# Attention scores at other places in the U products, x sums in column pieces, and two W2 loads moved ahead in their queue, in an eight-core layer kernel

**Profile.** How to read it: one execution, slowest core, us unless ns; L and a number is a source line. 1 busy time by engine, 2 the same in 40 slices (tenths; PEclk the granted TensorE clock), 3 DMA queues, 4 the chain that set the end, 5 groups by cost and what they waited for, 6 DMA issues and landing times.

```text
span 3120.2 us, 40443 instructions; the slowest of 8 cores (3101.3 to 3120.2 us)
## 1 busy us (share of the span) xinstructions
PE 3048.6 (98%) x14680; PEld 1357.6 (44%) x14976; DVE 1400.7 (45%) x2177; ACT 774.4 (25%) x979; POOL 125.5 (4%) x241
## 2 busy tenths in 40 slices
PE   7998999999999999999999999999999999999999
PEld 3453334444444444444444444444444444444444
DVE  1445665555555555576777777773111200111110
ACT  1353442333333333243343434330000000000000
POOL 3100000000000000000000000000000000000000
PEclk9999999999999999999999999999999999999999
DMA  9992468878787878478777777667999999886761
GB/s 173 203 216 61 168 215 174 169 169 163 169 167 164 174 161 176 110 191 182 204 190 202 192 200 198 190 172 228 300 286 298 288 318 276 265 263 222 257 228 68
DMA packets 320031, 628.18 MB, mean 201 GB/s; under 512 B 73824, under 2 KB 244832, under 8 KB 292576
## 3 DMA queue, kind: packets, MB, share of 16 engines
q1 hardware_dynamic: 183312, 344.02, 35.4%
q0 software_dynamic: 34128, 143.15, 28.7%
q10 hardware_dynamic: 102400, 138.42, 12.9%
HBM read 532.73 MB, written 204.47 MB: 236 GB/s over the span
## 4 chain that ended last, share of the span: by engine, by line
PE 92%; DMA 3%; issue 2%; DVE 2%; POOL 1%; ACT 1%; ACTq 0%; DVEq 0%; POOLq 0%; SPq 0%
PE ps L1244 48%; PE ps L1271 31%; PE ps L1063 6%; PE ps L1135 5%; PE ps L1193 2%; DMA t1b<-s_t 1%; DMA w2b<-w 1%; DVE xq L584 1%; DMA bs<-s_wb 0%; PE ps L1083 0%; PE ps L1167 0%; DMA wvb<-wvb_ 0%; DVE negm L706 0%; POOL wob L439 0%; POOL wvab L450 0%
## 5 line engine op out<-in xcount | busy, mean ns | idle before, releaser
L1244 PE MATMUL ps<-xq,wset 128*128 128x512 bf16 x5000 | 1145.3, 379 | 9.2 <-issue 2.2
L1271 PE MATMUL ps<-db,da 128*128 128x512 bf16 x4390 | 962.4, 379 | 4.7
L1244 PEld LDWEIGHTS ps<-xq,wset 128*128 128x128 bf16 x5120 | 493.9, 98 | 620.9 <-issue 37.9
L1271 PEld LDWEIGHTS ps<-db,da 128*128 128x128 bf16 x4480 | 438.4, 98 | 528.6
L834 DVE TENSOR_TENSOR acc<-acc,ps 128x1024 f32<-128x1024 f32 x96 | 113.4, 1218 | 851.5 <-PE ps L1271 792.5
L1244 PE MATMUL ps<-xq,raw 128*128 128x512 bf16 x2007 | 481.2, 380 | 7.7 <-ACT sil L974 4.0
L1244 PEld LDWEIGHTS ps<-xq,raw 128*128 128x128 bf16 x2048 | 197.3, 98 | 255.3 <-issue 25.1
L1135 PE MATMUL ps<-bs,xq 128*128 128x512 bf16 x877 | 200.3, 386 | 20.8 <-ACT rbuf L945 10.0
L1063 PE MATMUL ps<-wob,wvb 128*128 128x512 bf16 x873 | 196.3, 381 | 4.4 <-DMA wvb<-wvb_ 3.2
L1001 ACT ACTIVATE wst<-ps 128x1024 bf16<-128x1024 f32 x128 | 131.7, 1029 | 129.7 <-PE ps L1193 119.5
L985 ACT ACTIVATE t1ev<-ps 128x1024 bf16<-128x1024 f32 x128 | 123.9, 1022 | 146.5 <-PE ps L1193 146.5
(11 more groups left out here) (96 smaller groups left out, 1682.7 us busy)
## 6 DMA issues: line engine op xcount, KB each, us to landing
db<-s_ws SPq DMA_DIRECT2D x70, 2048.0 KB, 12.1
raw<-w POOLq DMA_DIRECT2D x64, 1024.0 KB, 11.2
s_hs<-hid SPq DMA_DIRECT2D x64, 896.0 KB, 6.8
s_ws<-wsb ACTq DMA_DIRECT2D x64, 896.0 KB, 5.6
da<-s_hs SPq DMA_DIRECT2D x56, 1024.0 KB, 14.9
w2b<-w POOLq DMA_DIRECT2D x64, 512.0 KB, 15.3
s_t<-t1ev ACTq DMA_DIRECT2D x64, 512.0 KB, 9.0
t1b<-s_t SPq DMA_DIRECT2D x128, 256.0 KB, 5.8
```

The source lines that it names most:

```text
L1244: mm = eng.matmul(bank(ubank(u, pos)), lhs[:, c * 1024 + d * 128:c * 1024 + (d + 1) * 128], xq[:, XBLK[i] * 8192 + d * 1024 + q * 512:XBLK ...
L1271: mm = eng.matmul(ps[:, PAIR[tt] * 1024 + c * 512:PAIR[tt] * 1024 + (c + 1) * 512], da[slot][:, kk * 512 + tt * 128:kk * 512 + (tt + 1) * ...
```

**Timings so far.**

- median of 3 runs: 3112.07 us
- the runs: 3111.47, 3112.07, 3313.57 us
- the profiled execution: 3121.78 us, span of its slowest core (core 0) 3120.2 us
- spans of the eight cores: 3101.3 to 3120.2 us
- granted TensorE clock, mean of a core: 0.996 to 0.998 of full speed
- busy share of the span, core 0: PE 98%, DVE 45%, ACT 25%, POOL 4%
- U stage with its scores, core 0: 274.0 to 503.2 us
- busy in 380 to 460 us: PE 70.56, DVE 51.69, ACT 35.91 of 80 us

**Task.**

```python
xn = layernorm(x)                                  # (8, 2048, 2048)
# attention: q and k of rank 64, shared by all 16 heads
qf = xn @ Wq.T; kf = xn @ Wk.T                     # (b, 2048, 64)
head_f = ones((16, 64))
attn = softmax(einsum('hr,bir,bjr->bhij', head_f, qf, kf))   # the same for every head
v = (xn @ Wv.T), split into 16 heads
attn_out = concat_heads(attn @ v) @ Wo.T
# feed-forward, H = 8192
hidden = fwht(silu(xn @ W1.T) * (xn @ W3.T))       # normalized Walsh-Hadamard over H
out = x + attn_out + hidden @ W2.T
```

**Modification.** There are three parts. The scores move to fixed places: one ahead of product 1 of each unit g from 1 to 11, and a second ahead of product 4 in units 3, 5, 7, 9 and 11; ACT now takes both copies of a unit (products 0 and 1) before it takes exponents. The last two sums of x (blocks 6 and 2) are formed in four pieces of 256 columns, in which each piece serves two units, in place of four pieces over the depth that were wanted whole. POOL issues the first two W2 loads behind the first two raw loads, ahead of the third and fourth.

```diff
--- before.py
+++ after.py
@@ -29,7 +29,7 @@
 UX = (1, 0, 4, 2, 3, 5, 6)
 UB = (0, 1, 2, 6, 3, 4, 5)
 NG = 16
-SCORE = [49 * i // 8 for i in range(16)]
+SCORE_AT = [(g, pos) for g in range(1, 12) for pos in ((1, 4) if g % 2 and g > 1 else (1,))]
 
 
 
@@ -477,12 +477,16 @@
                     eng.wait_ge(fold_full, 2 * (n - 4) + 2)
                 eng.dma_start(out=cols(w2b, n % 4, 2048), in_=w2[n]).then_inc(w2_in[n % 4], 16)
 
-            for n in range(4):
+            for n in range(2):
                 load_raw(n)
-            n1 = 0
+            for n in range(2):
+                load_w2(n)
+            for n in range(2, 4):
+                load_raw(n)
+            n1 = 2
             for u in range(NU):
                 for f in folds(u + 2):
-                    if f < NB:
+                    if f < NB and f >= n1:
                         load_w2(n1)
                         n1 += 1
                 n = 2 * (u // 4 + 2) + u % 2
@@ -570,22 +574,28 @@
                     eng.wait_ge(ln_norm, TT)
                 if blk == 4:
                     evicted(eng, ("qk", 1))
-                if blk == 6:
-                    eng.wait_ge(wb_out[0], 16 * 4)
-                    eng.wait_ge(wb_out[1], 16 * 3)
                 if blk == 1:
                     evicted(eng, ("qk", 1))
                     eng.wait_ge(xs_done, 4)
-                if blk == 2:
-                    eng.wait_ge(xs_done, 16)
-                p0, p1, op = {5: (0, 1, ALU.add), 1: (1, 3, ALU.subtract), 4: (0, 3, ALU.add),
-                              6: (2, 3, ALU.add), 2: (2, 0, ALU.subtract)}[blk]
+                p0, p1, op = {5: (0, 1, ALU.add), 1: (1, 3, ALU.subtract), 4: (0, 3, ALU.add)}[blk]
                 for d in range(0, 8, 2):
                     eng.tensor_tensor(out=xquarter(blk, d), in0=xquarter(p0, d), in1=xquarter(p1, d),
                                       op=op).then_inc(xs_done, 1)
 
             def xquarter(i, d):
                 return xq[:, i * 8192 + d * 1024:i * 8192 + (d + 2) * 1024]
+
+            def x_sums_low(c):
+                xcol = xq[:].rearrange("p (i d t) -> p i d t", i=7, d=8)
+                t = slice(c * 256, (c + 1) * 256)
+                if c == 0:
+                    eng.wait_ge(wb_out[0], 16 * 4)
+                    eng.wait_ge(wb_out[1], 16 * 3)
+                eng.tensor_tensor(out=xcol[:, 6, :, t], in0=xcol[:, 2, :, t], in1=xcol[:, 3, :, t],
+                                  op=ALU.add).then_inc(xs_done, 1)
+                eng.wait_ge(xs_done, 13 + 2 * c)
+                eng.tensor_tensor(out=xcol[:, 2, :, t], in0=xcol[:, 2, :, t], in1=xcol[:, 0, :, t],
+                                  op=ALU.subtract).then_inc(xs_done, 1)
 
             evict_wvo(0)
             evict_wvo(2)
@@ -608,8 +618,8 @@
                 if g == QK_AT + 1:
                     x_sums(1)
                     x_sums(4)
-            x_sums(6)
-            x_sums(2)
+            for c in range(4):
+                x_sums_low(c)
             wb_sums(7)
 
 
@@ -696,25 +706,30 @@
                     eng.tensor_tensor(out=o[:, 3:5, :], in0=v[:, 2:4, :], in1=v[:, 0:2, :],
                                       op=ALU.subtract).then_inc(wsum, 1)
 
-            for q in range(7 * NG):
-                g, pos = divmod(q, 7)
-                if q in SCORE:
-                    i = SCORE.index(q)
-                    eng.wait_ge(sc_full, 4 * i + 4)
-                    if i >= 2:
-                        eng.wait_ge(sc_exp, 2 * i - 2)
-                    eng.reduce_max(out=negm[:, i % 2:i % 2 + 1], in_=ps[:, 2048:4096], axis=AXX,
-                                   negate=True).then_inc(negm_done, 1)
-                if q - 4 in SCORE:
-                    softmax_end(SCORE.index(q - 4))
-                if q - 6 in SCORE and SCORE.index(q - 6) % 2 == 1:
-                    a_sums(SCORE.index(q - 6) // 2)
-                u_combine(g, pos)
-                if q == 7 * NG - 2:
+            def row_max(i):
+                eng.wait_ge(sc_full, 4 * i + 4)
+                if i >= 2:
+                    eng.wait_ge(sc_exp, 2 * i - 2)
+                eng.reduce_max(out=negm[:, i % 2:i % 2 + 1], in_=ps[:, 2048:4096], axis=AXX,
+                               negate=True).then_inc(negm_done, 1)
+
+            for g in range(NG):
+                for pos in range(7):
+                    if pos == 1 and (g - 1, 4) in SCORE_AT:
+                        softmax_end(SCORE_AT.index((g - 1, 4)))
+                    if pos == 4 and (g, 1) in SCORE_AT:
+                        softmax_end(SCORE_AT.index((g, 1)))
+                    if (g, pos) in SCORE_AT:
+                        row_max(SCORE_AT.index((g, pos)))
+                    if pos == 6:
+                        for i in range(TT):
+                            if i % 2 == 1 and SCORE_AT[i] in ((g - 1, 4), (g, 1)):
+                                a_sums(i // 2)
+                    u_combine(g, pos)
+                if g == NG - 1:
                     w_sums(0, 0)
                     w_sums(0, 1)
-                if pos == 6:
-                    u_sums(g)
+                u_sums(g)
             w_sums(0, 2)
 
             def fold_sums(n):
@@ -930,31 +945,33 @@
                 rows = cols(abuf, i % 4, T)
                 eng.activation(out=rows, in_=rows, func=AF.Copy, scale=arcp[:, i % 2:i % 2 + 1]).then_inc(a_done, 1)
 
-            for q in range(7 * NG):
-                g, pos = divmod(q, 7)
-                if q in SCORE:
-                    exponent(SCORE.index(q))
-                if q - 4 in SCORE:
-                    scale_rows(SCORE.index(q - 4))
-                if q - 8 in SCORE and SCORE.index(q - 8) % 2 == 1:
-                    store_a(SCORE.index(q - 8) // 2)
-                if pos == 0:
-                    eng.wait_ge(u_full, uf(g, 0))
-                    if g >= 1:
-                        eng.wait_ge(ucomb, ustep(g - 1, "c22"))
-                    eng.activation(out=cols(rbuf, 0, 512), in_=bank(xbank(g, 0)), func=AF.Copy).then_inc(ucopy, 1)
-                if pos == 1:
-                    eng.wait_ge(u_full, uf(g, 1))
-                    eng.activation(out=cols(rbuf, 1, 512), in_=bank(xbank(g, 1)), func=AF.Copy).then_inc(ucopy, 1)
-                if pos == 3 and g >= 1:
+            for g in range(NG):
+                eng.wait_ge(u_full, uf(g, 0))
+                if g >= 1:
+                    eng.wait_ge(ucomb, ustep(g - 1, "c22"))
+                eng.activation(out=cols(rbuf, 0, 512), in_=bank(xbank(g, 0)), func=AF.Copy).then_inc(ucopy, 1)
+                eng.wait_ge(u_full, uf(g, 1))
+                eng.activation(out=cols(rbuf, 1, 512), in_=bank(xbank(g, 1)), func=AF.Copy).then_inc(ucopy, 1)
+                if (g - 1, 4) in SCORE_AT:
+                    scale_rows(SCORE_AT.index((g - 1, 4)))
+                if (g, 1) in SCORE_AT:
+                    exponent(SCORE_AT.index((g, 1)))
+                if g >= 1:
                     store_u(g - 1)
-                if pos == 4:
-                    eng.wait_ge(ucomb, ustep(g, "w"))
-                    if g >= 1:
-                        eng.wait_ge(us_done, 4 * g)
-                    else:
-                        eng.wait_ge(wb_out[1], 16 * 5)
-                    eng.activation(out=blocks(usb)[:, 15, :], in_=bank(xbank(g, 4)), func=AF.Copy).then_inc(uc21, 1)
+                for i in range(TT):
+                    if i % 2 == 1 and SCORE_AT[i] in ((g - 2, 4), (g - 1, 1)):
+                        store_a(i // 2)
+                if (g, 4) in SCORE_AT:
+                    scale_rows(SCORE_AT.index((g, 1)))
+                    exponent(SCORE_AT.index((g, 4)))
+                eng.wait_ge(ucomb, ustep(g, "w"))
+                if g >= 1:
+                    eng.wait_ge(us_done, 4 * g)
+                else:
+                    eng.wait_ge(wb_out[1], 16 * 5)
+                eng.activation(out=blocks(usb)[:, 15, :], in_=bank(xbank(g, 4)), func=AF.Copy).then_inc(uc21, 1)
+                if (g, 1) in SCORE_AT and (g, 4) not in SCORE_AT:
+                    scale_rows(SCORE_AT.index((g, 1)))
             store_u(NG - 1)
 
             def copy_r2(u):
@@ -1110,8 +1127,8 @@
                     if pos == 2:
                         eng.wait_ge(s1_free[1], s1_tenants[1])
                         eng.wait_ge(xs_done, 12)
-                    if pos == 3:
-                        eng.wait_ge(xs_done, 20)
+                if hf == 0 and i % 2 == 0 and pos == 3:
+                    eng.wait_ge(xs_done, 14 + i)
                 if g == 8:
                     eng.wait_ge(wb_in[pos], 16)
                 if g >= 1:
@@ -1167,10 +1184,11 @@
                                 mm = eng.matmul(ps[:, b * 1024 + o * 512:b * 1024 + (o + 1) * 512], cols(wqkb, d, 128),
                                                 xq[:, c:c + 512], start=(d == 0), stop=(d == DT - 1))
                         mm.then_inc(s1_full, 1)
-            for q in range(7 * NG):
-                if q in SCORE:
```

(7 more changed lines are left out.)

**Estimate beforehand.** The prediction took TensorE (98% busy) to bound the kernel and summed its terms as -5 - 3.5 + 10 - 4 = -2.5 us, forecasting 3110 us, with 3102 to 3118 us in 8 of 10 cases.

**After the run.** Slower: a run takes 1.0% more time than it did.

The changed kernel is slower: 1.0102 times the kernel before, 95% interval 1.0073 to 1.0131. It took 3141.66, 3143.48 and 3145.36 us, against 3111.47 and 3112.07 us before; the medians over all runs, 3196.49 and 3172.22 us, are lifted by runs in which one die had a lower clock, and the ratio leaves these out. The profiled execution has a span of 3143.5 us on its slowest core, core 2; the other cores have 3128.3 to 3142.0 us.

A forecast was written before the change was run, and what follows sets the result against it.

The forecast's parts named there:

- the mechanism ahead of the second scores: Doubled units: the row maximum on VectorE starts 2 to 3 us late, and PE waits as long ahead of product 4.
- its cost, 10 us: Doubled units: five waits ahead of product 4, of which unit 7's vanishes; about 10 us lost.
- the wait in unit 7: Doubled unit 7: of the five waits ahead of product 4, this one vanishes in the reload of bs.
- its way to the slower side: Doubled units: a_sums await the previous pair's late store; VectorE falls a further 2 to 3 us behind in each; 3121 us.
- the gain at the start, 5 us: Start of U's stage: waits of 2.2 and 6.1 us go, a 3 us combine wait comes; gain about 5 us.
- the small waits of units 1 to 11, 3.5 us: Units 1 to 11: four copy and combine waits mostly go, part handed to the bs reload's DMA wait; gain about 3.5 us.
- the step to the W1 products, 4 us: Transition after U's stage: the W2 wait (3.7 us) and 0.5 us for the first raw sums go; 4 us gained.

**Why the prediction was wrong: the loss was priced as idle time only, and the chain through the stores was left out of the sum.**

The forecast was 3110 us, from four terms: 5 us gained at the start of U's stage, 3.5 us of small waits gained, 10 us lost ahead of the second scores of the doubled units, 4 us gained at the step to the W1 products. The changed kernel took 3142 to 3145 us, 1.0102 times the kernel before.

**The main cause.** Two row tiles in one unit leave three products and a score, 5.7 us, for a chain of maximum and exponents that takes 5.5 us. With five pair sums on VectorE ahead of the maximum, and their stores issued behind late exponents, that chain no longer fits, and PE, which bounds the kernel, stands still: on core 2 its waits in U's stage and at the step behind it are 37.9 us in place of 17.4 us, and its matmuls take 10.6 us longer. With the scores, and the order of VectorE and ACT that goes with them, put back as before, and the x sums and W2 loads of the change kept, the kernel took 0.9993 times the kernel before. With the pair sums moved behind the maximum, two row tiles in three products cost no wait, and the ratio was 1.0039; with the stores cut to an eighth on top of that it was 0.9988. So closeness alone is not the cause: it leaves no room for the order on VectorE and the landing of the stores, and these two make the loss together. Small stores also mean less traffic, and that part was not separated.

**Right: the mechanism ahead of the second scores.** The forecast was a maximum 2 to 3 us late in every doubled unit. The trace has it: in unit 5 the score ran at 350.06 us and the maximum at 353.06, and PE waited 2.04 us. With the pair sums moved behind it, the maximum came 0.93 us after the score. In units 7 and 11 it was far later than forecast, 11.6 and 9.6 us behind its score, as VectorE stood there for a store.

**Mis-sized: its cost, 10 us.** Core 2 waited 14.8 us in these five places (3.09, 2.04, 2.94, 3.81 and 2.94). The step that failed was that the wait in unit 7 would vanish in the reload of `bs` through s_wb. Each piece of that reload waits for the product of unit 7 that frees its place, so late products made late loads. From the end of product 0 of unit 7 to the last product that waits for a piece it took 30.9 us before (383.66 to 414.51, core 2) and 39.4 us after (381.05 to 420.41, core 2). PE still waited 4.1 us for pieces, against 4.0 us before. A sixth wait of 0.86 us stood ahead of unit 6's score.

**Missed: the waits for the last combine, 9.6 us.** The forecast had the pair sums' wait for the store of the pair before only as its way to the slower side, at 2 to 3 us a unit and 3121 us in all. In the changed kernel VectorE stood 8.04 us for one such store and PE 5.83 us behind it. With the stores alone issued earlier on ACT, ahead of the exponents, these waits were 0.2 us or less, while those ahead of the second scores stayed at 14.7 to 19.0 us.

**Missed: the clock, 10.6 us.** On core 2 the stage took 31.7 us longer, of which only 20.5 us were waits. All but 0.5 us of the rest is matmuls at a lower mean granted clock: 0.81 from 380 to 480 us, 0.91 over the stage against 0.97 before. The two levels are in the trace: 32 matmuls took 7.08 us at full speed, and 8.77, 8.01 and 9.42 us behind waits of 2.04, 2.94 and 3.81 us; eight took 3.57 us behind the 5.83 us, and 1.89 us at full speed. A wait of 3.09 us was followed by 7.08 us, so not every wait costs this. The Trainium skill, "TensorE: Matmul & The Clock Gate", section "Part 1: The HAM clock gate (the "warmup" mystery)", says that "K is binary": the clock has only two states, 1.2 and 2.4 GHz. Eight matmuls in 3.57 us against 1.89 us agree, and a mean of 0.81 is then a mixture of both levels. The forecast priced a wait at its length alone. On core 2 about half as much as the added waits came on top.

**Mis-sized: the gain at the start, 5 us.** The waits for the x sums and for the copy behind the first exponents did go. But product 6 of unit 0 now waits for a combine that stands behind the last store of s_wb. This shows in the changed kernel's timeline, core 2:

```profile
284.33 0.46 SPq L350 DMA_DIRECT2D s_wb<-wbh  x1
288.35 0.69 DVE L680 TENSOR_TENSOR usb<-ps,rbuf 128x512 bf16<-128x512 f32 x1 [3.91 <-DMA s_wb<-wbh]
...
289.19 6.21 PE L1152 MATMUL ps<-bs,xq 128*128 128x512 bf16 x16 [5.38 <-DVE usb L680]
```

The forecast said 3 us for this wait, and it was 4.7 to 5.4 us over the eight cores. On core 2 the waits at the start came to 6.7 us before, so only 1.3 us were saved (on core 0 they were 8.4 us before and 4.8 us after). The store, issued 4 us before it landed, was the floor, and neither the column pieces nor the new places of the scores touch it.

**Mis-sized to the other side: the small waits of units 1 to 11, 3.5 us.** On core 2 they were 6.2 us before, two for a combine (2.4 us) and three for an ACT copy (3.8 us); the forecast counted four in all. All five went, and none was handed to the wait for pieces of `bs`.

**Half right: the step to the W1 products, 4 us.** The wait for W2, 1.6 to 3.9 us on six of eight cores, is gone on all. But the new loops take the first raw sums behind the last combine, a change of order that the forecast overlooked:

```profile
531.13 0.68 DVE L690 TENSOR_TENSOR usb<-lin,ps 128x512 bf16<-128x512 f32 x1
531.73 1.22 DVE L701 TENSOR_TENSOR wset<-raw 128x2048 bf16<-128x2048 bf16 x1
...
533.20 3.40 PE L1262 MATMUL ps<-xq,wset 128*128 128x512 bf16 x8 [3.14 <-DVE wset L701]
```

PE waits 2.2 to 3.1 us there on every core, against 0.5 to 1.4 us before. With that order alone undone it was 0.5 or 0.6 us on seven of eight cores.

**The sum on core 2.** Start -1.3 us, small waits -6.2, pieces of `bs` +0.1, second scores +14.8, unit 6's score +0.9, last combines +9.6, first raw sums +2.6: together the 20.5 us of added waits. The two terms that were not in the forecast's sum, the last combines and the clock, are 20.2 of the 31.7 us.

**What to carry to other kernels.**

Before work of a chain over three engines is packed closer, write down its length and the distance it gets: with 5.5 us in 5.7 us, every other instruction that the program puts ahead of a link on one of the three engines can become a wait of the busiest engine, so work that is no link of the chain (here the pair sums) goes behind it. Follow each buffer of that work to the store that frees it, at the later time at which the new order issues it. Price a cluster of waits on TensorE above its own length: here 20.5 us of more waiting came with 10.6 us of slower matmuls.

**What the runs showed of the hardware.**

A pair's store is two DMAs, and what else is in flight decides when it frees its source. In the changed kernel, core 2, one was issued at 356.16 and 356.72 us, ahead of the reload of `bs`, and freed VectorE and ACT at about 365.7 us, 9.0 us after its second DMA. One issued at 375.73 us, 5.3 us before the reload began, freed VectorE at 386.85 us, after 11.1 us. One issued in the midst of the reload, with DMA at 0.91 of its engines' time from 380 to 426 us, took 23.0 us. Timelines of core 2, the changed kernel first, then the kernel before, then the one with pair sums behind the maximum and stores cut to an eighth:

```profile
397.87 0.72 ACTq L929 DMA_DIRECT2D s_as<-asb  x1
...
420.86 1.11 ACT L939 ACTIVATE abuf<-ps,negm 128x1024 bf16<-128x1024 f32 x1 [9.53 <-DMA s_as<-asb]
```

```profile
389.43 0.65 ACTq L914 DMA_DIRECT2D s_as<-asb  x1
...
415.60 1.12 ACT L924 ACTIVATE abuf<-ps,negm 128x1024 bf16<-128x1024 f32 x1 [3.71 <-DMA s_as<-asb]
```

```profile
378.38 3.27 ACTq L929 DMA_DIRECT2D s_as<-asb  x1
...
401.58 1.11 ACT L939 ACTIVATE abuf<-ps,negm 128x1024 bf16<-128x1024 f32 x1 [10.47 <-DMA s_as<-asb]
```

The kernel before had such a store too, 26.2 us long, and no score of PE waited for it. The store of an eighth still took 23.2 us, so beside the reload its size did not shorten it. In all three ACT went on 0.5 to 1.1 us after PE had started on the last piece of `bs` that it waited for (420.41, 414.51 and 400.72 us). The stores stand in ACT's queue and the reload in SyncE's. The Trainium skill, "DMA: Bandwidth & Descriptors", section "Issuing engines are not separate DMA queues", says that DMAs from different engines run on the same 16 DMA engines and interleave; 23.0 us beside the reload against 9.0 us ahead of it agrees.

The issue alone can hold an engine. With the pair sums behind the maximum, ACT took 4.6 to 7.8 us over the eight cores to issue a store beside the reload, against 0.53 us for most others, and PE waited 2.4 to 5.6 us for the exponents behind it.
